# Squares on ScalarE, key scaling on VectorE, and the mask first: three edits in a two-layer decoder kernel

**Trace summary.** How to read it: one execution, slowest core, us unless ns; L and a number is a source line. 1 busy time by engine, 2 the same in 40 slices (tenths; PEclk the granted TensorE clock), 3 DMA queues, 4 the chain that set the end, 5 groups by cost and what they waited for, 6 DMA issues and landing times.

```text
span 696.0 us, 11930 instructions
## 1 busy us (share of the span) xinstructions
PE 647.4 (93%) x4216; PEld 439.0 (63%) x4216; DVE 463.0 (67%) x1298; ACT 380.3 (55%) x1099; POOL 192.9 (28%) x231
## 2 busy tenths in 40 slices
PE   7999999999999999879986879899999999999996
PEld 4676776766767667657663656665767677745543
DVE  2978786875898988988985568684324363584502
ACT  4766566666566766646762466676344345343311
POOL 1221111365565756855134034100000000100101
PEclk9999999999999999999997999999999999999999
DMA  9300000000000000000000000930000000000000
GB/s 283 104 1 1 2 1 1 2 1 1 0 1 2 1 1 1 1 1 2 1 1 1 0 1 2 323 130 1 1 1 0 2 1 1 0 1 0 16 0 15
DMA packets 12729, 15.78 MB, mean 23 GB/s; under 512 B 2168, under 2 KB 9216, under 8 KB 12288
## 3 DMA queue, kind: packets, MB, share of 16 engines
q1 hardware_dynamic: 12384, 14.88, 6.5%
q10 hardware_dynamic: 288, 0.16, 0.1%
HBM read 14.51 MB, written 0.52 MB: 22 GB/s over the span
## 4 chain that ended last, share of the span: by engine, by line
PE 72%; DVE 18%; ACT 6%; issue 2%; POOL 1%; DMA 0%; POOLq 0%; DVEq 0%; SPq 0%; ACTq 0%
PE ring L839 8%; PE ptb L850 8%; PE obank L943 7%; PE ring L916 7%; PE ptb L931 6%; PE ring L868 5%; PE obank L951 4%; PE misc L986 3%; DVE arena L1339 3%; ACT arena L640 3%; PE misc L896 3%; DVE arena L1322 3%; PE misc L897 2%; PE ring L858 2%; PE ring L750 2%; PE ptb L703 2%
## 5 line engine op out<-in xcount | busy, mean ns | idle before, releaser
L640 ACT ACTIVATE arena<-ring,arena 128x256 f32<-128x256 f32 x256 | 129.0, 519 | 5.3 <-DVE arena L1322 5.2
L1339 DVE TENSOR_SCALAR arena<-arena 128x256 f32<-128x256 f32 x256 | 90.7, 399 | 0.0
L1322 DVE TENSOR_REDUCE arena<-ring 128x4 f32<-128x1024 f32 x56 | 68.3, 1220 | 28.6 <-PE ring L916 28.5
L1298 DVE COPY arena<-ptb 128x512 f32<-128x512 f32 x128 | 81.9, 681 | 0.0
L943 PE MATMUL obank<-arena 128*64 128x256 f32 x512 | 72.1, 404 | 3.9 <-ACT arena L616 3.9
L916 PE MATMUL ring<-arena 64*128 64x256 f32 x512 | 73.5, 406 | 0.8 <-ACT arena L640 0.6
L931 PE MATMUL ptb<-ident,arena 128*128 128x128 f32 x512 | 67.8, 276 | 3.2 <-DVE arena L1298 1.8
L578 ACT ACTIVATE arena<-ring,arena 128x512 f32<-128x512 f32 x64 | 42.4, 688 | 49.7 <-PE ring L839 48.5
L931 PEld LDWEIGHTS ptb<-ident,arena 128*128 128x128 f32 x512 | 59.4, 142 | 7.3 <-issue 2.3
L850 PEld LDWEIGHTS ptb<-arena 128*128 128x128 f32 x512 | 59.1, 192 | 3.9 <-issue 3.3
L850 PE MATMUL ptb<-arena 128*128 128x128 f32 x512 | 60.0, 275 | 0.0
(11 more groups left out here) (242 smaller groups left out, 1147.7 us busy)
## 6 DMA issues: line engine op xcount, KB each, us to landing
arena<-in_M_w_dram SPq DMA_DIRECT2D x16, 256.0 KB, 3.8
arena<-in_F_h_dram SPq DMA_DIRECT2D x2, 1024.0 KB, 7.9
arena<-in_B_wkv_dram SPq DMA_DIRECT2D x1, 1024.0 KB, 9.8
arena<-in_F_w_dram SPq DMA_DIRECT2D x3, 256.0 KB, 5.4
rows<-in_rows_dram SPq DMA_DIRECT2D x1, 612.0 KB, 8.5
arena<-in_A_wv_dram SPq DMA_DIRECT2D x1, 512.0 KB, 5.9
x_res<-in_x_dram SPq DMA_DIRECT2D x1, 512.0 KB, 8.5
ctx_tok<-in_ctx_dram SPq DMA_DIRECT2D x1, 512.0 KB, 9.6
```

Source lines behind the costliest of these rows:

```text
L640: ins = nc.scalar.activation(probs[g % 4][:, c, h, :], ring[:, ring_at["S", g, h] % RING, c * S:(c + 1) * S], ACT.Exp, bias=negmax[:, i, q ...
L1298: nc.vector.tensor_copy(probsT[g % 2][:, :, :, c * P:(c + 1) * P].rearrange("p h k q -> p (h k) q"), ptb[:, c, :].rearrange("p (k q) -> p ...
L1322: ins = nc.vector.tensor_reduce(dst[:, i1, q1, :, :].rearrange("p c h -> p h c"), ring[:, r:r + 2, :].rearrange("p h (c k) -> p h c k", c= ...
L1339: ins = nc.vector.tensor_scalar(a, a, rsum[:, i, q, k // 2, k % 2:k % 2 + 1], None, ALU.mult)
```

**Starting point.**

| | us |
|---|---|
| median of 3 runs | 696.67 |
| the profiled execution, its own time | 697.76 |
| its span in the trace | 696.0 |
| TensorE busy | 647.4 (93%) |
| VectorE busy | 463.0 (67%) |
| ScalarE busy | 380.3 (55%) |
| GpSimd busy | 192.9 (28%) |
| TensorE's share of the chain of waits that ended last | 72% |
| VectorE's share of it | 18% |

**Computes.**

```python
x = layernorm(x + attention(x))            # 16 heads of 64, q, k, v and out projections
x = layernorm(x + cross_attention(x, ctx)) # 16 heads of 64
x = layernorm(x + block(x))                # pre-LN, causal attention with 16 heads of 8, then a top-2-of-8 mixture of experts

# inside cross_attention: queries and keys are normalised per head, and one learned "null" key is added
q = q / max(norm(q), 1e-12) * q_scale
k = k / max(norm(k), 1e-12) * k_scale
probs = softmax(8.0 * q @ k.T)             # over 256 keys and the null key

# inside the causal attention of the block
att = where(tril, q @ k.T / sqrt(8), -inf)
att = softmax(att)
```

**Patch.** Three edits. (1) ScalarE computes the squares of each key and query piece directly from the PSUM bank, just before it copies the piece; GpSimd's 32 multiplications go. `ksq` becomes four pieces large. ScalarE waits for the previous sequence's sum of that piece before it overwrites it. (2) The 16 multiplications of keys with their inverse norms go from GpSimd, at s0 - 5 + r, to VectorE, at s0 - 4 + r, behind a wait for `krn`. (3) In the narrow stage the mask matmul starts the accumulation (384 columns in one piece, `causal` now with zeros in the middle) and the scores are added to it. The masks of heads 0 and 1 of the next step are issued ahead of the third transpose group, those of heads 2 and 3 at the step's start.

```diff
-        causal, identb = sb("causal", [P, P], BF16), sb("identb", [P, P], BF16)
+        causal, identb = sb("causal", [P, P + S], BF16), sb("identb", [P, P], BF16)
-        ksq, qsq = take([P, 2, H // 2, A]), take([P, PAIRS, S])
+        ksq, qsq = take([P, 4, H // 2, A]), take([P, PAIRS, S])
...
-                    pool_extras[s0 - 5 + r].append(("khat", b, r))
+                    dve_extras[s0 - 4 + r].append(("khat", b, r))
...
 # ScalarE, extras of a wide step
                         if kind == "K":
...
+                            if b >= 1:
+                                act.wait_ge(ksum_part, 4 * b + r - 3)
+                            elif r < 2:
+                                act.wait_ge(null_ready, 1)
+                            nc.scalar.activation(ksq[:, r, :, :].rearrange("p h a -> p (h a)"), src, ACT.Square).then_inc(ksq_ready, 1)
                             nc.scalar.copy(ktok[b % 3][:, c, hf * 512:(hf + 1) * 512], src).then_inc(ring_free, 1)
                         elif kind == "Q":
...
-                            nc.scalar.copy(qT_all[b % 2][:, 2 * r:2 * r + 2, :], src.rearrange("p (a s) -> p a s", a=2)).then_inc(ring_free, 1)
+                            if b >= 1 and r == 0:
+                                act.wait_ge(misc_done, misc_at["sq", b - 1, 0] + 1)
+                            src = src.rearrange("p (a s) -> p a s", a=2)
+                            nc.scalar.activation(qsq[:, 2 * r:2 * r + 2, :], src, ACT.Square).then_inc(qsq_ready, 1)
+                            nc.scalar.copy(qT_all[b % 2][:, 2 * r:2 * r + 2, :], src).then_inc(ring_free, 1)
...
 # TensorE, narrow stage
+                def mask(g, r):
+                    if g >= 1:
+                        pe.wait_ge(c_ring_free, G * (g - 1) + r + 1)
+                    nc.tensor.matmul(ring[:, r, 0:SW], identb[:, :], causal[:, :], start=True, stop=False, skip_group_check=True)
...
+                        for r in range(0 if s == 0 else 2, G):
+                            mask(s, r)
                         for c, cols_c in enumerate((slice(0, P), slice(P, SW))):
                             for r in range(G):
-                                if s >= 1 and c == 0:
-                                    pe.wait_ge(c_ring_free, G * (s - 1) + r + 1)
...
-                        for r in range(G):
-                            nc.tensor.matmul(ring[:, r, :].rearrange("p (x k) -> p x k", k=P)[:, 0:3:2, :], identb[:, :],
-                                             causal[:, :].unsqueeze(1).broadcast_to([P, 2, P]), start=False, stop=True,
-                                             skip_group_check=True).then_inc(c_ring_done, 1)
...
                     for e in c_then[s]:
                         narrow_extra(e, s)
+                    if 0 <= s < NGR - 1:
+                        mask(s + 1, 0)
+                        mask(s + 1, 1)
                     if CT <= s < NGR + CT:
                         narrow_tiles(s - CT, 2)
...
 # VectorE, extras of a wide step
-                            nc.vector.tensor_reduce(kss[:, o:o + H // 2], ksq[:, r % 2, :, :], AX.X, ALU.add).then_inc(ksum_part, 1)
+                            nc.vector.tensor_reduce(kss[:, o:o + H // 2], ksq[:, r, :, :], AX.X, ALU.add).then_inc(ksum_part, 1)
...
+                        elif kind == "khat":
+                            n = CB * H // 4
+                            dve.wait_ge(krn_ready, b + 1)
+                            k3 = ktok[b % 3][:, :, :].rearrange("p c (h a) -> p (c h) a", a=A)[:, n * r:n * r + n, :]
+                            nc.vector.tensor_tensor(k3, k3, krn[:, n * r:n * r + n].unsqueeze(2).broadcast_to([P, n, A]), ALU.mult)\
+                                .then_inc(khat_ready, 1)
...
 # GpSimd, wide stage
-                            nc.gpsimd.tensor_tensor(ksq[:, r % 2, :, :], k2, k2, ALU.mult).then_inc(ksq_ready, 1)
-                            nc.gpsimd.tensor_tensor(qsq[:, 2 * r:2 * r + 2, :], q2, q2, ALU.mult).then_inc(qsq_ready, 1)
-                            ch.step(nc.gpsimd.tensor_tensor(krn[:, :], kss[:, :], half[:, 0:CB * H], ALU.pow))
-                            nc.gpsimd.tensor_tensor(k3, k3, krn[:, n * r:n * r + n].unsqueeze(2).broadcast_to([P, n, A]), ALU.mult)\
-                                .then_inc(khat_ready, 1)
+                            nc.gpsimd.tensor_tensor(krn[:, :], kss[:, :], half[:, 0:CB * H], ALU.pow).then_inc(krn_ready, 1)
```

More of the change, by code:

```diff
@@ L183, in decoder @@
         nkr, nks = take([P, A]), take([P, 1])
-        wtmp = ksq[:, :, :, :].rearrange("p i h a -> p (i h) a")
+        wtmp = ksq[:, 0:2, :, :].rearrange("p i h a -> p (i h) a")
         lst, lmv = take([P, CB, 6]), take([P, 2, CB, 2])
@@ L263, in decoder @@
         pt_done, pt_free, o_done, o_free = sem("pt_done"), sem("pt_free"), sem("o_done"), sem("o_free")
+        krn_ready = sem("krn_ready")
         khat_ready, ksum_ready = sem("khat_ready"), sem("ksum_ready")
@@ L744, in narrow_step @@
                             pe.wait_ge(ring_free, len(ring_at))
+                        for r in range(0 if s == 0 else 2, G):
+                            mask(s, r)
                         for c, cols_c in enumerate((slice(0, P), slice(P, SW))):
                             for r in range(G):
-                                if s >= 1 and c == 0:
-                                    pe.wait_ge(c_ring_free, G * (s - 1) + r + 1)
                                 lanes = slice(RG * r, RG * (r + 1))
-                                nc.tensor.matmul(ring[:, r, cols_c], qTc[lanes, b % 2, c * P:(c + 1) * P], kzn[lanes, b % 2, q, 0:(c + 1) * P],
-                                                 start=c == 0, stop=c == 1, skip_group_check=True)
-                        for r in range(G):
-                            nc.tensor.matmul(ring[:, r, :].rearrange("p (x k) -> p x k", k=P)[:, 0:3:2, :], identb[:, :],
-                                             causal[:, :].unsqueeze(1).broadcast_to([P, 2, P]), start=False, stop=True,
-                                             skip_group_check=True).then_inc(c_ring_done, 1)
+                                ins = nc.tensor.matmul(ring[:, r, cols_c], qTc[lanes, b % 2, c * P:(c + 1) * P], kzn[lanes, b % 2, q, 0:(c + 1) * P],
+                                                       start=False, stop=True, skip_group_check=True)
+                                if c:
+                                    ins.then_inc(c_ring_done, 1)
                     for e in c_first[s]:
@@ L1460, in _ @@
                 ch.step(nc.gpsimd.memset(causal[:, :], 0.0))
-                nc.gpsimd.affine_select(out=causal[:, :], in_=causal[:, :], compare_op=ALU.is_ge, fill=MASKED,
-                                        base=0, pattern=[[-1, P]], channel_multiplier=1)
+                for k in (0, 2):
+                    nc.gpsimd.affine_select(out=causal[:, k * P:(k + 1) * P], in_=causal[:, k * P:(k + 1) * P], compare_op=ALU.is_ge, fill=MASKED,
+                                            base=0, pattern=[[-1, P]], channel_multiplier=1)
                 nc.gpsimd.tensor_copy(identb[:, :], ident[:, :])
```

16 lines of the change are left out of this document (removed).

**Forecast.** TensorE, busy 647.4 of 696.0 us, was taken to bound the kernel. Gaps and clock 8.97, less 0.7 for squares, plus 0.5 for the mask, gave 8.8 us saved: 688.0 us, range 682.5 to 694.0.

**Outcome.** Change in run time: -0.9%.

The changed kernel takes 690.23 us, median of 4 runs (690.07 to 690.79). The kernel before took 696.99 on the same chips, median of 4. The ratio is 0.991, 95% interval 0.989 to 0.993. The forecast was 688.0 with a range of 682.5 to 694.0. In the profiled executions the time fell from 697.76 to 690.29, the span from 696.0 to 688.5: 7.5 us where 8.8 had been forecast.

The account below looks back on a forecast made before the run.

Parts of the forecast that it names:

- The gaps: Nine TensorE gaps in cross-attention, between 204 and 304 us, 9.41 us in sum; 7.27 us of them taken as recovered.
- the 1.98 us gap: TensorE gap at 283.79 us; only 0.8 us counted as recovered, since a meeting with GpSimd's layer norm was to stay.
- Squares on ScalarE: 32 added squares, 19 us in all, mostly hidden in ScalarE's wait before the exponentials; 0.7 us charged.
- The two uncovered places: At 241.00 and 289.30 us, where copy L594 frees `misc` behind a query piece; 0.5 and 0.2 us charged for squares.
- khat on VectorE: 16 added multiplications, 11 us, offset by stretches that go; net 0 taken, with the wait for `krn` free by 1 us.
- The clock, 1.7 us: Half-clock stretch of 3.40 us behind TensorE's 2.57 us gap; its loss of 1.7 us counted as recovered.
- The mask, 0.5 us: Narrow stage: early masks add about 0.3 us in front, take 0.34 behind; a gain of 0.5 us in all.
- ScalarE takes over: Rival: squares fall on the path in eight steps around the gaps, giving back 4.6 us; 692.5 us, chance 0.14.
- Masks cost: Rival: the narrow stage pays 3.4 us for wider masks instead of winning 0.5; 691.9 us, chance 0.10.
- nothing happens: Rival: the stretched instructions were slack and the gaps come back under another name; 695.5 us, chance 0.06.
- VectorE stalls on khat: Rival: `krn` is late or a GpSimd power holds khat, putting 14.8 us on the path; 702.8 us, chance 0.06.
- Everything is recovered: Rival: all 11.1 us of gaps and clock, and 3 of the mask's 5.4, are won; 682.6 us, chance 0.14.

Follow-up runs that it names:

- e5_idle_pool: The changed kernel plus 48 GpSimd multiplications of 512 columns at the old places, results read by nobody; 697.97 us, ratio 1.001 to the kernel before.
- e3_squares_only: The changed kernel with khat back on GpSimd and the old mask, so only the squares moved; 691.51 us, ratio 0.992 to the kernel before.
- e4_khat_only: The changed kernel with the squares back on GpSimd and the old mask, so only khat moved; 691.04 us, ratio 0.992 to the kernel before.
- e1_old_mask: The changed kernel with the mask behind the scores as before, keeping squares on ScalarE and khat on VectorE; 690.05 us, ratio 0.991 to the kernel before.
- e2_mask_only: The kernel before with the mask edit alone; 698.26 us, ratio 1.001 to the kernel before.
- e10_best_old_mask: The changed kernel with GpSimd's memset and ScalarE's null-weight copies issued earlier, and the mask behind the scores as before; 686.73 us, ratio 0.986 to the kernel before.
- e6_early_memset: The changed kernel with GpSimd's 1536-column memset issued at step 55 instead of 63; 689.87 us, ratio 0.988 to the kernel before.
- e7_null_first: The changed kernel with ScalarE copying the null key's weights ahead of the query piece's square and copy; 689.74 us, ratio 0.988 to the kernel before.
- e9_late_start: The changed kernel with TensorE's first matmul waiting for one more weight load; 691.8 us, ratio 0.993 to the kernel before.
- e11_best_late_start: The changed kernel with the memset and null-weight copies issued earlier and TensorE's first matmul waiting for one more weight load; 687.22 us, ratio 0.988 to the kernel before.

**Why the prediction held, point by point.**

The time came out 2.2 us above the forecast, inside the range, and the mechanism in cross-attention was the one foretold. Three terms of the sum were off, and that one of them was off the other way is luck. By its steps:

- **The gaps.** Forecast 7.27 us of nine gaps less 0.7 for squares, net 6.6; measured 7.53. Step by step it was a little low in the gains: the 1.98 us gap went whole, where 0.8 had been taken, because a meeting with the layer norm on GpSimd was to stay. It did not: the timeline of GpSimd and VectorE has the layer norm's last step at 272.33, beside a 4-column instruction that it holds to 0.40 us, and over when the normalisations come.

```profile
272.33 0.73 POOL L1531 TENSOR_TENSOR y<-y,x_res 128x256 f32<-128x256 f32 x1
...
272.69 0.40 DVE L1327 TENSOR_TENSOR arena<-arena 128x4 f32<-128x4 f32 x1
...
274.80 0.35 DVE L1355 TENSOR_SCALAR arena<-arena 128x256 f32<-128x256 f32 x1
```

- **Why they went.** e5_idle_pool shows it: GpSimd's 48 instructions, with no result that anyone uses, bring back 13.6 us of VectorE's busy time and the whole 7 us. Of the results of these 48, TensorE waited between 200 and 304 us only for the last query square, in the gap of 1.46 us. That wait is gone where the squares alone moved (e3_squares_only). Where khat alone moved, and no longer stands between the squares in GpSimd's queue, 0.30 us of it are left (e4_khat_only).
- **Squares on ScalarE.** Their cover, the wait ahead of the exponentials, was read rightly: it shrank by 12.8 us. The two uncovered places were the two named; they cost 0.8 us where 0.7 was charged. The duration taken from another activation was 15% too long, 688 ns for 598. (The upper bound of 13.7 us should read 24 x 0.58 = 13.9; nothing hangs on it.)
- **khat on VectorE.** 688 ns and no wait, as the nearest row had it; no `krn` came late and no GpSimd power held it. e4_khat_only prices this edit alone at 6.1 us gained. The warning of the Trainium skill, "SBUF — State Buffer", section "Who interferes with whom", fits the wide multiplications here, beside which 4-column instructions with two SBUF operands take up to 0.99 us instead of 0.16. For the power it does not fit: four of the 16 khat multiplications, themselves with two SBUF operands, ran wholly inside a GpSimd power, and each took 0.69 us like the others. The sum had rightly gone by the row.
- **The clock, 1.7 us: the step that failed.** The prediction booked the 1.7 whole, "as no wait of that length is left ahead", and its sum ends at 304 us. The stretch at 303.9 did go. But at step 64 a wait of 2.05 us already stood in the kernel before, with full clock behind it; in the changed kernel it is 2.19 us, comes 9.5 us earlier, and has half clock behind it. The sum at half clock stayed 17.1 us, so this term was worth 0 and not 1.7. With the mask's 0.5 too much and the gaps' 0.96 too little it makes 1.24 of the 1.3 us between the sum of 8.8 and the span's 7.5: without the gaps' error the miss would have been 2.2.
- **The mask, 0.5 us.** Nothing, in e1_old_mask, e2_mask_only and e10_best_old_mask. The idle time only changed its name: the transposes' 5.6 us fell to 1.0 and the masks got 6.3. In a narrow step of the changed kernel two masks stand ahead of the third transposes and two ahead of the scores, as the prediction had placed them; the last exponential (L539) ends at 419.65, and the scores start 0.32 us behind it, where they had started 0.06 ahead of it. More than 0.3 us was one of the prediction's own signs of being wrong, and it is met in every narrow step behind the first. The timeline of TensorE and ScalarE:

```profile
417.23 1.04 PE L713 MATMUL ptb<-ident,arena 128*128 128x128 f32 x8
418.11 0.69 PE L719 MATMUL ring<-causal,identb 128*128 128x384 bf16 x2
418.91 0.66 PE L713 MATMUL ptb<-ident,arena 128*128 128x128 f32 x4
419.13 0.52 ACT L539 ACTIVATE arena<-ring,arena 128x256 f32<-128x256 f32 x1
419.40 0.64 PE L719 MATMUL ring<-causal,identb 128*128 128x384 bf16 x2
419.97 0.94 PE L765 MATMUL ring<-arena 32*128 32x128 f32 x16
```

  What the minima win by having no masks behind the scores, the scores lose by having two masks ahead. In this step it is, from the end of the last exponential to VectorE's next minimum, 1.31 us now (419.65 to 420.96) and was 1.33 (422.25 to 423.58). The timelines of VectorE, before and now:

```profile
423.58 0.42 DVE L1138 TENSOR_REDUCE arena<-ring 128x2 f32<-128x256 f32 x1 [0.76 <-PE ring L753]
...
420.96 0.42 DVE L1154 TENSOR_REDUCE arena<-ring 128x2 f32<-128x256 f32 x1 [1.51 <-PE ring L765]
```

- **The rivals.** "ScalarE takes over" fell: between 200 and 304 us TensorE waits for its copies in two steps, not in eight. "Masks cost" and "nothing happens" fell with the intervals above. "VectorE stalls on khat" fell with the idle time of 0.0. "Everything is recovered" (682.6) fell too: the lowest of the four runs is 690.07.

The 0.7 us that the medians show less than the spans (6.8 against 7.5) lie within the scatter of the runs, since those of one kernel differ by up to 5.2 us (e6_early_memset).

**What to carry to other kernels.**

A wide GpSimd instruction beside a busy VectorE is paid for by VectorE, whoever needs its result: look in the timeline for small VectorE instructions that last until GpSimd's ends, and price the edit by those, not by GpSimd's share of busy time. Removing a third of such instructions can bring most of what removing all brings (e4_khat_only), so the instructions are not priced one by one. When one engine's gap goes, read on to the next long wait in the program and do not book a half clock as recovered unless all such waits are short; and before a new instruction goes ahead of a copy that frees a shared buffer, see whether that copy can go first (e7_null_first).

**What the runs showed of the hardware.**

- A GpSimd memset of 1536 columns, which reads nothing, held a pair of VectorE normalisations to 2.43 us that takes 1.08 us without it. A GpSimd power of 5.4 us holds nothing of the kind: in the changed kernel's timeline of GpSimd and VectorE a khat multiplication, a 4-column instruction and a normalisation keep their lengths inside it. In the kernel before, 17 of VectorE's 4-column multiplications, sums and minima overlapped only GpSimd multiplications of 512 columns, and 12 of them took over 0.3 us; 24 overlapped only a power, and none took over 0.16.

```profile
209.71 5.43 POOL L1542 TENSOR_TENSOR arena<-arena,const 128x32 f32<-128x32 f32 x1 [11.83 <-DVE arena L1304]
...
212.92 0.69 DVE L1428 TENSOR_TENSOR arena<-arena 128x512 f32<-128x512 f32 x1
...
285.11 5.45 POOL L1561 TENSOR_TENSOR arena<-arena,const 128x32 f32<-128x32 f32 x1
...
285.68 0.16 DVE L1364 TENSOR_TENSOR arena<-arena 128x4 f32<-128x4 f32 x1
285.77 0.36 DVE L1355 TENSOR_SCALAR arena<-arena 128x256 f32<-128x256 f32 x1
```

- Whether a wait of TensorE of about 2 us is followed by 3.4 us at 1.2 GHz is not settled by its length. Nine of the profiled kernels have this wait, at the same matmul at the end of the wide stage. Half clock begins within 1.2 us of its end in six of them (2.04 us in e2_mask_only and e3_squares_only, 2.05 in e7_null_first, 2.06 in e5_idle_pool, 2.19 in the changed kernel and e4_khat_only) and not in three (2.05 in the kernel before, 2.19 in e1_old_mask and e9_late_start). Between kernels with nearly the same instructions the time at half clock ranged from 6.8 to 23.9 us, worth 8.5 us of span. A difference of 1 to 3 us between two spans is therefore read only after half of this sum has been taken from both, and even then no closer than about 1 us (e9_late_start and e11_best_late_start are 0.9 and 0.7 us off). What decides it at a given gap stays open.
